# A fast 2x2 product unit with its sums in place of the other quarter, its products in another order, and its row copies split

## The edit

T1 now goes into R12's buffer and needs only R11 and R12 landed; it is made in the unit before. T2 is R22 minus T1 (before, it was made in the same way but third), and T3 is T2 minus R11, into R11's buffer, after P1. P7 reads R11's buffer and P5 R12's. A unit's products run P3, P1, P2, P6, P7, P5, P4 on TensorE (before: P1, the P4 of the unit before, P3, P2, P6, P7, P5). GpSimd makes the first two M copies ahead of the last two B copies. ScalarE's and VectorE's row copies are issued in groups of four (two in the last unit) with other work between them, and ScalarE's exp comes ahead of the U4 copy.

```diff
@@ -78,9 +78,7 @@
         if not fast(u):
             products += [(u, q) for q in range(4)]
         else:
-            products += [(u, "P1")] + ([(u - 1, "P4")] if fast(u - 1) else [])
-            products += [(u, "P3"), (u, "P2"), (u, "P6"), (u, "P7"), (u, "P5")]
-    products.append((LAST, "P4"))
+            products += [(u, p) for p in ("P3", "P1", "P2", "P6", "P7", "P5", "P4")]
     done_at, count = {}, 0
     for u, name in products:
         count += PAIR if fast(u) else 2 * PAIR
@@ -89,20 +87,20 @@
 
     released = []
     for u in range(UNITS):
-        released += [(u, q) for q in ((R22, R12, R11, R21) if fast(u) else (R11, R12, R22, R21))]
+        released += [(u, q) for q in ((R22, R11, R12, R21) if fast(u) else (R11, R12, R22, R21))]
     buffer_of, landed_at, had_before, uses = {}, {}, {}, [0] * W_BUFFERS
     for n, (u, q) in enumerate((u, q) for u in range(UNITS) for q in range(4)):
         had_before[u, q] = released[n - W_BUFFERS] if n >= W_BUFFERS else None
         buffer_of[u, q] = n if n < W_BUFFERS else buffer_of[had_before[u, q]]
         uses[buffer_of[u, q]] += 1
         landed_at[u, q] = uses[buffer_of[u, q]] * DMA
-    last_reader = {R11: "P5", R12: "P7", R22: "P6", R21: "P4"}
+    last_reader = {R11: "P7", R12: "P5", R22: "P6", R21: "P4"}
 
     def chain_at(u, name):
         return (u - FIRST_FAST) * CHAIN + {"P1": 1, "U2": 2, "P7": 3, "U4": 4}[name]
 
     def sums_at(u, name):
-        return (u - FIRST_FAST) * SUMS + {"T1": 1, "T3": 2, "T2": 3, "T4": 4}[name]
+        return (u - FIRST_FAST) * SUMS + {"T1": 1, "T2": 2, "T3": 3, "T4": 4}[name]
 
     def part_at(u, name):
         order = ("C11", "C22", "C12", "C21") if fast(u) else ("C12", "C22", "C11", "C21")
@@ -254,7 +252,7 @@
             quad, i = 2 * expert + j, u % SLOTS
             return (M_sb[Q * i:Q * i + R, u // SLOTS * NA + FOUR * ah + a, :], C_sb[Q * quad:Q * quad + R, ah, :])
 
-        def copy_rows(engine, copy, copied, before, u, ah, parities):
+        def copy_whole_rows(engine, copy, copied, u, ah, parities):
 
             for name in (("C11", "C12") if ah == 0 else ("C21", "C22")):
                 engine.wait_ge(part_made, part_at(u, name))
@@ -262,6 +260,8 @@
                 for j in range(2):
                     last = copy(*rows_from(1 - odd, u, ah, j))
             last.then_inc(copied, 1)
+
+        def copy_first_rows(engine, copy, copied, before, u, ah, parities):
             engine.wait_ge(copied, before + 2 * ah + 1)
             for odd in parities:
                 for j in range(2):
@@ -362,12 +362,14 @@
             pool.wait_ge(padded, 2)
             pool.wait_ge(B_landed, DMA)
             pool.wait_ge(sums_made, 2)
-            for b in range(NB):
-                if b >= DUO:
-                    pool.wait_ge(Bx_done, b - 1)
-                stage_B(b)
-
-            for f, (b, blk) in enumerate(finals):
+            def stage_duo(b):
+                for d in range(DUO):
+                    if b >= DUO:
+                        pool.wait_ge(Bx_done, b + d - 1)
+                    stage_B(b + d)
+
+            def stage_M(f):
+                b, blk = finals[f]
                 if f == 0 or blk != finals[f - 1][1]:
                     pool.wait_ge(rows_copied, (blk + 1) * SLOTS * ROW_STEPS)
                     if blk == BLOCKS - 1:
@@ -378,14 +380,24 @@
                                       M_sb[:, bass.ds(adapters[b] + blk * NA, 1), :].rearrange("p a n -> p (a n)")
                                       ).then_inc(M_staged, 1)
 
+            for b in range(0, NB - DUO, DUO):
+                stage_duo(b)
+            for f in range(2):
+                stage_M(f)
+            stage_duo(NB - DUO)
+            for f in range(2, len(finals)):
+                stage_M(f)
+
         @block.scalar
         def _(act):
             load_A(act, 0, 0, A_FIRST)
             load_A(act, 1, A_FIRST, HALF)
 
-            def copy_rows_of(u, ah):
-                parities = range(1) if u == LAST else range(2)
-                copy_rows(act, nc.scalar.copy, rows_copied, u * ROW_STEPS, u, ah, parities)
+            def whole_rows(u, ah):
+                copy_whole_rows(act, nc.scalar.copy, rows_copied, u, ah, range(1) if u == LAST else range(2))
+
+            def first_rows(u, ah):
+                copy_first_rows(act, nc.scalar.copy, rows_copied, u * ROW_STEPS, u, ah, range(1) if u == LAST else range(2))
 
             def copy_chain(u, name):
 
@@ -418,29 +430,34 @@
                     act.wait_ge(F_added, 2 * f + 2)
                     store(act, f)
 
-            copy_rows_of(0, 0)
+            whole_rows(0, 0)
+            first_rows(0, 0)
             act.wait_ge(AG_T_done, QUADS)
             nc.scalar.copy(AG_T[:], ps_F[0][:, 0:P]).then_inc(AG_T_copied, 1)
-            copy_rows_of(0, 1)
+            whole_rows(0, 1)
+            first_rows(0, 1)
             for u in range(FIRST_FAST, UNITS):
                 if sums_duo(u) is not None:
                     for d in range(DUO):
                         copy_BxT(sums_duo(u) + d)
+                whole_rows(u - 1, 0)
                 copy_chain(u, "P1")
-                copy_rows_of(u - 1, 0)
-                copy_rows_of(u - 1, 1)
+                first_rows(u - 1, 0)
+                whole_rows(u - 1, 1)
                 copy_chain(u, "U2")
+                first_rows(u - 1, 1)
                 if g_duo(u) is not None:
                     for d in range(DUO):
                         copy_GT(g_duo(u) + d)
                 store_final(u - 1, "end")
                 copy_chain(u, "P7")
-                copy_chain(u, "U4")
                 if sums_duo(u) is not None:
                     exps(sums_duo(u))
+                copy_chain(u, "U4")
                 store_final(u, "mid")
-            copy_rows_of(LAST, 0)
-            copy_rows_of(LAST, 1)
+            for ah in range(2):
+                whole_rows(LAST, ah)
+                first_rows(LAST, ah)
             act.wait_ge(F_added, 2 * OUTSIDE[-1] + 2)
             store(act, OUTSIDE[-1], CB // 2, CB)
 
@@ -569,26 +586,26 @@
 
             def sum_T1(u):
 
+                W_here(u, R11)
                 W_here(u, R12)
+                subtract(W_of(u, R12), W_of(u, R12), W_of(u, R11))
+
+            def sum_T2(u):
+
+                W_here(u, R22)
+                dve.wait_ge(product_done, done_at[u, "P3"])
+                dve.wait_ge(W_sums, sums_at(u, "T1"))
+                subtract(W_of(u, R22), W_of(u, R22), W_of(u, R12))
+
+            def sum_T3(u):
+
                 dve.wait_ge(product_done, done_at[u, "P1"])
-                subtract(W_of(u, R11), W_of(u, R12), W_of(u, R11))
-
-            def sum_T3(u):
-
-                W_here(u, R22)
-                dve.wait_ge(W_sums, sums_at(u, "T1"))
-                subtract(W_of(u, R12), W_of(u, R22), W_of(u, R12))
-
-            def sum_T2(u):
-
-                dve.wait_ge(product_done, done_at[u, "P3"])
-                dve.wait_ge(W_sums, sums_at(u, "T3"))
-                subtract(W_of(u, R22), W_of(u, R22), W_of(u, R11))
+                dve.wait_ge(W_sums, sums_at(u, "T2"))
+                subtract(W_of(u, R11), W_of(u, R22), W_of(u, R11))
 
             def sum_T4(u):
 
                 dve.wait_ge(product_done, done_at[u, "P2"])
-                dve.wait_ge(W_sums, sums_at(u, "T2"))
                 subtract(W_of(u, R21), W_of(u, R21), W_of(u, R22))
 
             def C_part(u, name):
@@ -624,30 +641,34 @@
             sums_of_A()
             for u in range(FIRST_FAST):
                 plain_parts(u, 1)
-                if u == 1:
+                if u == FIRST_FAST - 1:
                     logits_table()
+                    sum_T1(FIRST_FAST)
                 plain_parts(u, 0)
                 if u == 0:
                     slot_table()
             logits_sums()
             for u in range(FIRST_FAST, UNITS):
-                if fast(u - 1):
-                    parts_C22_C12(u - 1)
-                sum_T1(u)
-                if fast(u - 1):
-                    part_C21(u - 1)
-                add_window(u - 1, "end")
+                sum_T2(u)
                 sum_T3(u)
-                sum_T2(u)
                 part_C11(u)
                 sum_T4(u)
                 add_window(u, "mid")
                 if sums_duo(u) is not None:
                     route(sums_duo(u))
-            parts_C22_C12(LAST)
-            copy_rows(dve, nc.vector.tensor_copy, last_rows, 0, LAST, 0, range(1, 2))
-            part_C21(LAST)
-            copy_rows(dve, nc.vector.tensor_copy, last_rows, 0, LAST, 1, range(1, 2))
+                elif u < LAST:
+                    sum_T1(u + 1)
+                parts_C22_C12(u)
+                if sums_duo(u) is not None and u < LAST:
+                    sum_T1(u + 1)
+                add_window(u, "end")
+                if u < LAST:
+                    part_C21(u)
+            for ah in range(2):
+                if ah == 1:
+                    part_C21(LAST)
```

(13 more changed lines are left out.)

## The program it belongs to

```python
def reference(x, itok_B_3_7, L0_cond_A, L0_cond_B, L0_ffn_gate_w, L0_ffn_expert_w):
    B_sel = B[adapter_ids]; A_sel = A[adapter_ids]          # ids = itok_B_3_7
    Bx = jnp.einsum('bni,bri->bnr', x, B_sel)
    cond = jnp.einsum('bnr,bor->bno', Bx, A_sel)
    gate_logits = jnp.einsum('bsh,he->bse', cond, gate_w)
    top_vals, top_idx = jax.lax.top_k(gate_logits, 2)
    probs = jax.nn.softmax(top_vals, axis=-1)
    w_e = jnp.einsum('bsk,bske->bse', probs, one_hot(top_idx, 8))
    expert_out = jnp.einsum('bsh,eho->bseo', cond, expert_w)
    return x + jnp.einsum('bseo,bse->bso', expert_out, w_e)
```

## Baseline

| what | before |
|---|---|
| time, median of 3 runs | 174.61 us (173.18 to 175.63) |
| the profiled execution's own time / its span | 173.26 us / 171.4 us |
| busy: PE, DVE, ACT, POOL | 154.0 us (90%), 108.6 (63%), 90.0 (52%), 25.9 (15%) |
| HBM read / written | 43.26 MB / 8.39 MB |
| the chain that ended last, by engine | PE 62%; DVE 17%; issue 7%; DMA 4%; ACT 3%; POOL 2% |
| sums of quarters, L568 on DVE | 24, 55.3 us busy, 2306 ns each |
| row copies to M, L263 and L268 on ACT | 60 each, 37.0 us busy each, 616 ns each |
| one W quarter by DMA | 1024 KB, 10.2 us from issue to landing (median) |

### Profiler output for the unedited kernel

The page is one execution under the profiler, slowest core; times in us unless marked ns, Lnnn a source line. Parts: engine busy times, 40 slices in busy tenths (PEclk is TensorE's granted clock), DMA queues, the critical chain, the costliest instruction groups (busy, mean ns, idle before and its releaser), DMA issues.

```text
span 171.4 us, 3283 instructions
## 1 busy us (share of the span) xinstructions
PE 154.0 (90%) x1263; PEld 103.0 (60%) x1263; DVE 108.6 (63%) x216; ACT 90.0 (52%) x166; POOL 25.9 (15%) x46
## 2 busy tenths in 40 slices
PE   6889999996599979998999379999999979999991
PEld 6456666653365645565566255566766656778880
DVE  2040301249901996699679925349998998699773
ACT  0000495729932996399649922229951996560000
POOL 4000000010000063007200841010101020033220
PEclk9999999999879999999999858999999999999999
DMA  4999999999999995999899911899258003309986
GB/s 126 413 424 426 409 378 424 415 422 424 426 361 398 426 421 197 354 419 426 304 405 421 422 57 25 289 393 293 109 182 310 6 0 122 122 0 393 365 328 264
DMA packets 9375, 51.86 MB, mean 302 GB/s; under 512 B 1168, under 2 KB 1552, under 8 KB 4368
## 3 DMA queue, kind: packets, MB, share of 16 engines
q1 hardware_dynamic: 8208, 48.44, 71.4%
q10 hardware_dynamic: 1152, 3.21, 5.1%
HBM read 43.26 MB, written 8.39 MB: 301 GB/s over the span
## 4 chain that ended last, share of the span: by engine, by line
PE 62%; DVE 17%; issue 7%; DMA 4%; ACT 3%; POOL 2%; SPq 1%; POOLq 0%; DVEq 0%; ACTq 0%
PE ps_X L662 23%; DVE W_sb L568 15%; PE ps_W L662 12%; PE ps_F L776 6%; PE ps_Y L662 5%; DMA W_sb<-W_dram 4%; PE ps_B L735 4%; PE ps_Z L662 4%; DVE x_keep L555 2%; POOL B_now L355 2%; ACT M_sb L263 1%; PE ps_Z L776 1%; ACT M_sb L268 1%; PE ps_Y L776 1%; PE ps_B L776 1%
## 5 line engine op out<-in xcount | busy, mean ns | idle before, releaser
L568 DVE TENSOR_TENSOR W_sb<-W_sb 128x2048 f32<-128x2048 f32 x24 | 55.3, 2306 | 8.4 <-PE ps_X L662 7.6
L263 ACT COPY M_sb<-C_sb 32x512 f32<-32x512 f32 x60 | 37.0, 616 | 3.9 <-DVE C_sb L622 2.1
L268 ACT COPY M_sb<-C_sb 16x512 f32<-16x512 f32 x60 | 37.0, 616 | 1.0
L662 PE MATMUL ps_X<-W_sb,S 128*64 128x256 f32 x192 | 24.1, 394 | 6.2 <-DVE W_sb L568 6.2
L355 POOL COPY B_now<-B_sb 128x128 f32 x8 | 10.6, 1325 | 82.9 <-PE ps_L L747 49.0
L662 PEld LDWEIGHTS ps_X<-W_sb,S 128*64 128x64 f32 x192 | 13.3, 140 | 15.2 <-DVE W_sb L568 7.8
L662 PE MATMUL ps_X<-W_sb,A_T 128*64 128x256 f32 x160 | 21.5, 385 | 0.8 <-DMA W_sb<-W_dram 0.4
L662 PE MATMUL ps_Y<-W_sb,A_T 128*64 128x256 f32 x160 | 21.2, 381 | 1.0 <-DMA W_sb<-W_dram 1.0
L662 PE MATMUL ps_W<-W_sb,A_T 128*64 128x256 f32 x160 | 21.0, 379 | 0.0
L776 PE MATMUL ps_F<-GT,M_now 128*128 128x256 f32 x64 | 17.2, 417 | 4.1 <-POOL M_now L377 4.1
L377 POOL COPY M_now<-M_sb 128x512 f32 x16 | 10.6, 667 | 55.5 <-PE ps_F L776 38.5
(11 more groups left out here) (92 smaller groups left out, 138.0 us busy)
## 6 DMA issues: line engine op xcount, KB each, us to landing
W_sb<-W_dram SPq DMA_DIRECT2D x31, 1024.0 KB, 10.2
x_keep<-x_dram SPq DMA_DIRECT2D x8, 1024.0 KB, 11.5
out_dram<-x_keep SPq DMA_DIRECT2D x10, 512.0 KB, 3.4
out_dram<-x_keep ACTq DMA_DIRECT2D x5, 512.0 KB, 3.1
W_sb<-W_dram SPq DMA_DIRECT2D x2, 256.0 KB, 4.2
W_sb<-W_dram SPq DMA_DIRECT2D x1, 512.0 KB, 5.5
B_sb<-B_dram SPq DMA_DIRECT2D x1, 512.0 KB, 20.1
A_T<-A_dram ACTq DMA_DIRECT2D x2, 160.0 KB, 4.4
```

The source lines that it names most:

```text
L263: last = copy(*rows_from(1 - odd, u, ah, j))
L268: last = copy(*first_rows_from(odd, u, ah, j))
L568: nc.vector.tensor_tensor(out, a, b, ALU.subtract).then_inc(W_sums, 1)
L662: return nc.tensor.matmul(acc[e * T:(e + 1) * T, 0:N], lhs[:, e:e + FOUR, :].rearrange("p a r -> p (a r)"), W_sb[buffer_of[u, q]][:, k, e, ...
```

## Timing with the edit

The kernel now needs 6.2% less time.

The changed kernel takes 162.72 us (162.41 to 162.83, 4 runs) against 173.9 us (172.94 to 175.63, 4 runs): a ratio of 0.938, 95% interval 0.9312 to 0.9447. The profiled span fell from 171.4 to 160.9 us, by 10.5.

A forecast was written before the change was run, and what follows sets the result against it. It took fast units to be bound by P1, T1, T3, T2, then P6; afterwards by TensorE, loads and ScalarE's loop. Gains 2.8 + 1.5 + 7 + 1 + 2 = 14.3 us, less about 1, gave 161 us, range 157 to 168.

The forecast's parts named there:

- a gain of 7 us for this unit: Unit 5: with both M copies early, bound by TensorE at 18.7 us instead of 25.73, a gain of 7.
- the final stood behind T2 and an M copy: Unit 5: its first final, 3.78 us instead of about 1.9, stood behind T2 and an M copy queued on GpSimd.
- T1, T3 and T2 in a row on VectorE hold up P6, and now P6 finds T2 ready: Fast units: P1, then three VectorE sums of 2.30 us each, then P6 set the end; the change removes P6's wait.
- T1 is made a unit early: Fast units: T1 made a unit early, T2 waiting only for P3 and T3 under P1 and P2 let P6 find T2 ready.
- Unit 2 gives 2.8 us: Unit 2: some 14 us of TensorE work, not all to be had because of loads and ScalarE's loop; gain 2.8 us.
- Units 3 and 4 give 1.5 us, since loads and the ScalarE loop are near their limits: Units 3 and 4: together about 1.5 us; loads take 15 us a unit, the ScalarE loop some 16 us.
- the loop that the prediction named: ScalarE's 10 us of row copies a unit, with VectorE's routing waiting for its exp: some 16 us.
- Unit 6 gives 1 us, unit 7 gives 2, and the tail stays: Unit 6: about 1 us (no x products, 16.8 instead of 17.82); unit 7: 2 us, its tail unchanged.
- The way to the other side: ScalarE's U2 and P7 copies delay P5 and P4: 2.5 us lost in each of six units, 175 us; slower: chance 0.02.
- The allowance of about 1 us for waits not seen: Whole kernel: about 1 us taken off the summed gain of 14.3 us for unseen waits.

## Looking back

### Why the prediction was right about the time, and where its steps missed

The forecast was 161 us with a range of 157 to 168; the kernel took 162.72 against 173.9 before. The gain has two causes that hardly overlap.

**The larger one is GpSimd's order (M copies ahead of the last two B copies), about 6 of the 10 to 11 us.** In unit 5 the kernel before put the M copies of the first finals behind two B copies. TensorE stood still for 4.15 us, and the final behind the wait took 3.78 us where it now takes 1.89. GpSimd's reordering alone took the kernel from 173.0 to 166.86 us; undoing it alone took the changed kernel from 162.72 to 168.83. Both differences are 6.1 us, and 4.15 + 1.89 is 6.0. (Taken by the ratios to the kernel before as it ran beside each, they are 6.0 and 7.1 us, so the split is good to about 1 us.) The prediction had a gain of 7 us for this unit; the stretch gave 6.09. It said that the final stood behind T2 and an M copy; the wait ended on the M copy, at 99.83 us. T2 had ended at 96.4 and held the final up only by way of GpSimd's first B copy, which ran slowly beside it (last section). It left open why the final was slow, which the traces show. TensorE was idle from 95.7 us on; the granted clock was 0.77 on average from 96 to 98 us and 0.50 from 98 to 102 (1.2 of 2.4 GHz). With the M copies early it stays at 1.00. By the Trainium skill, "TensorE: Matmul & The Clock Gate", Part 1, the array's clock is at its lower level when idle and activity releases it; the trace agrees, with 0.50 behind the idle stretch and 1.00 without it; in other runs some shorter waits, up to 3.31 us, left the clock at 1.00 (last section).

**The rest, about 4 us, is the new order of sums and products, but only together with the smaller groups of row copies.** With GpSimd's part in both, the kernel went from 166.86 to 162.72 us. The row copies without the new order brought nothing that can be measured (166.29 us); the new order on top of them brought the 3.6 us to 162.72. What it removes is P6's wait for VectorE's sums: 6.7 us in five units with GpSimd's part alone, and in the first of them P6 then took 3.61 us instead of 1.9. What it puts in their place is smaller: 1.83 us for a load at the start of unit 2 and 0.77, 0.65, 0.60, 0.28 and 0.19 us for ScalarE's copies and one of VectorE's parts. The new order without the smaller groups made the kernel slower than before: 193.49 us, or 190.02 us with GpSimd's old list. ScalarE then makes the U2 copy behind all sixteen row copies, and in the first of the two runs TensorE waited 22.8 us for it over six units, in five of them followed by a product at a lower clock (3.27 to 3.68 us instead of 1.9).

Point by point:

- *T1, T3 and T2 in a row on VectorE hold up P6, and now P6 finds T2 ready.* Right: the sums' waits for P1 and P6's wait for the sums are gone in the changed kernel. VectorE's share of the chain fell from 17% to 3%, though it still makes 24 sums of 2.3 us.
- *T1 is made a unit early.* This was told as part of what frees P6, and it isn't: with T1 back in its own unit the kernel took 162.39 us. By the traces what counts is that T1 no longer waits for P1 (its result goes to the other buffer; with T1 in its own unit it began at 53.07 us in unit 3, P1 at 54.21), that P3 comes first, and that T2 needs only T1 and P3. These three were not tried one by one.
- *Unit 2 gives 2.8 us.* This step failed. The unit became shorter by 2.53 us but began 1.83 us later, 0.70 net. The forecast started it at 35.67 us as before, yet its first product is now P3, which needs the third quarter to land, where P1 needed the first. With P1 first it began at 35.61 us with everything else but the order changed. TensorE's timeline after:

```profile
35.23 0.43 PE L826 MATMUL ps_F<-AG_own,fold 128*128 128x64 f32 x2
37.50 1.95 PE L683 MATMUL ps_Z<-W_sb,S 128*64 128x256 f32 x16 [1.83 <-DMA W_sb<-W_dram]
```

An earlier start would not by itself have brought unit 3 forward. In unit 2 the changed kernel makes T1 of unit 3 ahead of C22 and C12, T1 waited 3.07 us for its load, and P3 of unit 3 waited 0.28 us for C12. VectorE's timeline after:

```profile
49.97 2.29 DVE L585 TENSOR_TENSOR W_sb<-W_sb 128x2048 f32<-128x2048 f32 x1 [3.07 <-DMA W_sb<-W_dram]
```

- *Units 3 and 4 give 1.5 us, since loads and the ScalarE loop are near their limits.* Measured 1.17, all of it in unit 3 (16.69 to 15.52 us); unit 4 took 16.68 in both kernels. In unit 3 TensorE was busy for 15.47 us and the DMA engines had a share of 1.01, so both are full. In unit 4 the chain that ended last runs over ScalarE's row copies from 72.72 us on, and the x products waited 0.65 us for its copy to GT behind them: there the loop that the prediction named held. Which limit binds where was not tried by a run.
- *Unit 6 gives 1 us, unit 7 gives 2, and the tail stays.* Measured 0.16, 2.89 and -0.51. The logits and transposes of unit 6 took 1.00 and 0.47 us where 0.9 for both had been put in. Unit 7's stretch to the end of P5 lost the P4 that had stood in it (1.73 us) and the wait for its sums (1.12). The tail now begins with P4's wait of 0.60 us for ScalarE's P7 copy.
- *The way to the other side: the U2 and P7 copies between groups of row copies hold up P5 and P4.* In the changed kernel P5 waited 0.8 us in all for U2 and P4 0.6 us for P7. The danger was real, though: with the old grouping P5's wait for U2 came true, and the kernel took 30.8 us more than the changed one.

The terms summed to 14.3 us and the span fell by 10.5. Unit 2 is the largest part of that gap (2.1 us), then units 5 (0.9) and 6 (0.8), the tail (0.5) and units 3 and 4 (0.3), with unit 7 making 0.9 good. The allowance of about 1 us for waits not seen covered a part of it. That the forecast still came within 1.7 us of the time is in part luck: it took its gain from 174.61 us, the median of three runs, while the stretches are those of an execution of 173.26.

### What to carry to other kernels

When a sum is moved off TensorE's path, look at what stood in its shadow: here another engine's copy list was harmless in the old order and cost 30.8 us in the new one until it was cut into smaller groups. A small copy that a product waits for belongs ahead of copies that are needed later, and the price of its lateness is the wait and, often, a slow clock behind it. When a different product comes first, check when its operand lands.

### What the runs showed of the hardware

**GpSimd's copies stand still beside VectorE's sums.** The same 128x128 copy to B_now took 0.29 us alone (at 36.59 us in the kernel before) and 2.44 us when a sum of 2.3 us ran on VectorE. In the changed kernel even the 128x24 copy to sums_now, 0.20 us elsewhere, took the length of T4 beside it. GpSimd's, then VectorE's timeline after:

```profile
92.07 0.29 POOL L355 COPY B_now<-B_sb 128x128 f32 x1
92.30 2.26 POOL L358 COPY sums_now<-sums 128x24 f32 x1
```
```profile
92.18 2.32 DVE L585 TENSOR_TENSOR W_sb<-W_sb 128x2048 f32<-128x2048 f32 x1
```

The copy ends at 94.56 us, right behind the sum's end at 94.50. Where the copy began first it was the sum that grew, and by little: in the kernel before one took 2.42 us that began 0.01 us behind a B copy (79.95 us), and one 2.50 us behind an M copy of 123.32 us, where 2.28 to 2.30 is usual. By the Trainium skill, "SBUF — State Buffer", section "SBUF: two separate sides", a VectorE operation with two SBUF inputs and a GpSimd operation that reads SBUF share a port pair as an exclusive lock, so that one blocks fully; these rows agree. In the kernel before, two such copies (1.62 and 2.44 us instead of 0.29 each, 3.5 us more) stood ahead of the M copy in unit 5, which accounts for most of the 4.15 us that TensorE waited there.

**A wait can cost more than its length.** Behind waits of 4.15 and 4.66 us the next group of products ran at a granted clock of 0.50, 3.78 and 3.68 us where 1.9 is usual; behind one of 0.77 us (P5 of unit 2 after the change) it ran at 1.00, in 1.95 us. In between the length does not settle it: behind 2.49, 3.23, 3.32 and 3.40 us the next group took 3.3 to 3.8 us, behind 2.34, 2.47, 3.17 and 3.31 us it took 1.95 at full clock, and behind 2.83 us it took 2.71. No run here varied one wait alone, so what decides between them is open. Two runs with the same waits in sum can differ by it: with the old row copies the six P5 took 19.3 us in one and 16.5 in the other.
